# Two diffusion steps of a graph kernel: TensorE transposes against DMA transposes of 16-bit halves

## The edit

Both steps are written anew; the split of the work between engines and its order within a turn change.

- The weights are kept in two tiles instead of three, and after the cut they are scaled, split into a high and a low 16-bit half (ScalarE, VectorE) and transposed by one DMA transpose of 128x4096 16-bit values, instead of by TensorE in float32. The spread (and, in the first step, the product) is split and transposed in the same way, by 128x1024.
- All products are three 16-bit matmuls (high by high, high by low, low by high). The weight matrices are split at the start of a step.
- The first step also multiplies its product with the second step's U2 and stores the result in halves; the second step multiplies its weights with that and adds the outcome, so it has no projection of its product.
- Search: of 7 (before 8) evaluations in the first step ScalarE makes 4, of 12 in the second 7 (before 5); the first tile is searched like the others. GpSimd has 8 links for an evaluation, not 11, and VectorE two small instructions behind a pass, not three.
- In the first step ties are dealt with in the branch alone: the tie instruction and GpSimd's addition are gone from the ordinary path. In the second, VectorE marks them in a tile of its own and GpSimd adds this while VectorE takes the next row maxima and the outcome of the product from PSUM.
- The logits' matmuls alternate between the two halves of the rows of TensorE (keys and queries are held twice).
- The pipeline is one turn deeper (turns -2 to 17 instead of -1 to 16).

```diff
-HALVINGS = (8, 12)
-SCALAR_HALVINGS = (4, 5)
+HALVINGS = (7, 12)
+SCALAR_HALVINGS = (4, 7)
...
+def split_matmul(pe, out, left, right, first=True, final=True, chunks=range(KT)):
+    terms = [(a, b, k) for a, b in ((0, 0), (0, 1), (1, 0)) for k in chunks]
+    for n, (a, b, k) in enumerate(terms):
+        last = pe.matmul(out, left(a, k), right(b, k), start=first and n == 0, stop=final and n == len(terms) - 1)
+    return last
...
+    probs = m.f32(144, 2, N)
...
+    halves, tied = m.f16(168, 2, N), m.f32(168, N)
+    turned = m.f16(176, 2, 2 * NT, P)
...
+                if exists(t, -2):
+                    if first_step:
+                        sp.wait_ge(a_low, t - 1)
+                        wait(sp, h_done, t - 2)
...
+                        sp.dma_start_transpose(a_turned, a_halves.rearrange("p a n -> p (a n)")).then_inc(a_landed, 16)
...
+                    sp.wait_ge(p_low, t)
+                    wait(sp, product, t - 2)
...
+                    sp.dma_start_transpose(turned[:, 1 - lane, :, :], halves.rearrange("p a n -> p (a n)")).then_inc(p_turned, 16)
+                    sp.wait_ge(x_low, t)
+                    wait(sp, x_used, t - 1)
...
+                    sp.dma_start_transpose(x_turned, x_halves.rearrange("p a n -> p (a n)")).then_inc(x_landed, 16)
...
+                if not first_step and exists(t, -1):
+                    pool.wait_ge(refined, t)
+                    pool.tensor_tensor(spare, spare, tied, ALU.add).then_inc(added, 1)
...
+                for k in range(scalar_steps):
...
+                    pool.wait_ge(passed, passes(t + 1, k + 1))
+                    chain.link(pool.tensor_tensor(of(nxt, LACK), of(nxt, LACK), of(nxt, RELUS), ALU.subtract))
...
+                    chain.link(pool.tensor_scalar(of(nxt, LACK), of(nxt, LACK), 0.0, enough - lacking, ALU.is_le, ALU.mult))
+                    chain.link(pool.tensor_tensor(of(nxt, LACK), of(nxt, LACK), ratios[:, k + 1:k + 2], ALU.add))
+                    chain.link(pool.tensor_tensor(of(nxt, NEG_CUT), of(nxt, LACK), cut, ALU.mult))
...
+                if not first_step:
+                    if exists(t, peek):
+                        row_max(t + peek, 1 - lane)
+                    if exists(t, -2):
+                        finish_product(t)
+                if here:
+                    dve.wait_ge(searched, passes(t + 1, 0))
+                    search(scalar_steps, scalar_steps + 1)
+                if first_step and exists(t, -2):
+                    finish_product(t)
+                if exists(t, -1):
+                    low_of_probs(t)
+                if here:
+                    search(scalar_steps + 1, all_steps - 1)
+                if exists(t, -1):
+                    low_of_spread(t)
+                if first_step and exists(t, peek):
+                    row_max(t + peek, lane)
+                if here:
+                    search(all_steps - 1, all_steps)
+                    narrow_to_eight(chain, lane, e, target)
...
+                if exists(t, 1):
+                    act.wait_ge(maxed, t + 2)
+                    wait(act, refined, t)
+                    act.activation(e, ps_logits, ACT.Exp, bias=of(nxt, NEG_MAX), accum_out=of(nxt, TOTAL)).then_inc(exp_done, 1)
+                if exists(t, -1):
+                    act.wait_ge(refined if first_step else added, t)
+                    wait(act, p_turned, 16 * (t - 1))
+                    act.activation(halves[:, 0, :], spare, ACT.Copy, scale=AT_SCALE).then_inc(p_high, 1)
+                evaluate(0)
...
+            def multiply(t, lane):
+                pe.wait_ge(p_turned, 16 * (t + 1))
...
+                split_matmul(pe, ps_a, lambda a, j: turned[:, lane, a * NT + j, :], lambda b, j: mix[:, j, b, :],
+                             chunks=range(NT)).then_inc(product, 1)
...
+                if exists(t, -1):
+                    spread_rows(t - 1)
                 if exists(t, 2):
+                    make_logits(t + 2, lane)
+                if first_step and exists(t, -2):
+                    use_product(t - 2)
+                if exists(t, -1):
+                    multiply(t - 1, 1 - lane)
+                    use_spread(t - 1)
```

More of the change, by code:

```diff
@@ L130, in wait, with next_cut @@
         eng.wait_ge(sem, value)
-AT_SCALE = 1024.0
-SHARE_STEPS = 11
+AT_SCALE = 16384.0
+SHARES, SHARE_STEPS = 15, 11
 def halving(k):
     return math.exp(-SEARCH / 2 ** (k + 1))
+def next_cut(k, evaluations):
+    if k + 1 < evaluations:
+        return halving(k + 1) / halving(k), halving(k + 1)
+    return (1.0 + 1e-6) / halving(k), 1.0
 def tile_rows(t):
@@ L880, in sem @@
             return ctx.enter_context(nc.semaphore(f"E{s}_" + name))
[L882 to L893, removed]
@@ new lines, in diffuse @@
+        half_passed, passed, pool_chain, lacking_known = sem("half_passed"), sem("passed"), sem("pool_chain"), sem("lacking_known")
+        turn_ready = sem("turn_ready")
+        dve_chain, fallback, refined = sem("dve_chain"), sem("fallback"), sem("refined")
+        tie_found, added = sem("tie_found"), sem("added")
+        p_high, p_low, p_turned, product = sem("p_high"), sem("p_low"), sem("p_turned"), sem("product")
+        spread, x_high, x_low, x_landed, x_stored, x_used = (sem("spread"), sem("x_high"), sem("x_low"), sem("x_landed"), sem("x_stored"),
+                                                             sem("x_used"))
@@ L898, in diffuse @@
         ps_logits = m.bank(0, 4)
-        ps_t, ps_x, ps_z = [m.bank(4), m.bank(5)], m.bank(6), m.bank(7)
+        ps_x, ps_a, ps_z, ps_h = m.bank(4), m.bank(5), m.bank(6), m.bank(7)
         def turns(eng, turn):
[L904 to L918, removed]
+            for t in (-2, -1, 0, 1):
+                turn(t, t % 2)
+            with eng.Fori(0, 6) as g:
+                for k in range(2):
+                    turn(g * 2 + (k + 2), k)
+            for t in range(14, NT + 2):
+                turn(t, t % 2)
         def exists(t, ahead):
             return not isinstance(t, int) or 0 <= t + ahead < NT
+        peek = 2 if first_step else 1
@@ L924, in _, with passes, in_lane @@
+        def passes(tile, k):
+            return tile * scalar_steps + k
+        def in_lane(t, lane):
+            return t * 8 + (16 - 8 * lane)
         @block.sync
         def _(sp):
[L926 to L931, removed]
-                    if not first_step:
[L933 to L936, removed]
-                    if first_step:
[L938 to L949, removed]
@@ new lines, in load_q @@
+            def load_q(t, lane):
+                for part in range(2):
+                    sp.dma_start(q_ring[64 * part:64 * part + 64, lane, :], queries_of(q_in, t)).then_inc(q_landed[lane], 16)
+            known, copied = (slice(0, 64), slice(64, P)) if first_step else (slice(64, P), slice(0, 64))
+            sp.dma_start(keys[copied, :], keys[known, :]).then_inc(keys_in, 16)
+            load_q(0, 0)
+            load_q(1, 1)
+            sources = (u_a, u_b, u_c) if first_step else (u_a,)
@@ new lines, in low_of_mix, with halve @@
+            def low_of_mix(t):
+                dve.wait_ge(h_high, t - 1)
+                dve.tensor_tensor(h_halves[:, 1, :], ps_h, h_halves[:, 0, :], ALU.subtract).then_inc(h_low, 1)
+            def halve(chain, e, cut, target, k, new):
+                enough, lacking = next_cut(k, all_steps)
+                chain.link(dve.scalar_tensor_tensor(junk_dve, e, cut, e, ALU.is_gt, ALU.mult, accum_out=below))
+                chain.link(dve.tensor_scalar(keep, below, target, enough - lacking, ALU.is_ge, ALU.mult))
+                chain.link(dve.tensor_scalar(new, keep, lacking, cut, ALU.add, ALU.mult))
@@ new lines, in turn, with search @@
+            def turn(t, lane):
+                if isinstance(t, int) and t == -2:
+                    prepare()
+                if isinstance(t, int) and t < 0:
+                    if exists(t, peek):
+                        row_max(t + peek, (t + peek) % 2)
+                    if t == -1:
+                        split_weights()
+                    return
+                here = exists(t, 0)
+                e, target = probs[:, lane, :], of(lane, TARGET)
+                chain = Chain(dve, dve_chain, t * dve_links)
+                def search(first, last):
+                    for k in range(first, last):
+                        halve(chain, e, of(lane, CUT) if k == scalar_steps else hi, target, k, hi)
+                if not first_step:
+                    if exists(t, peek):
+                        row_max(t + peek, 1 - lane)
[17 more added lines that the diff above has]
+                    narrow_to_eight(chain, lane, e, target)
+                if first_step and exists(t, -2):
+                    low_of_mix(t)
+                if here:
+                    decide(t, chain, lane, e, target)
+                    assert chain.n == dve_links, (chain.n, dve_links)
@@ L1070, in refine @@
```

(231 more changed lines are left out.)

437 lines of the change are left out of this document (194 added, 243 removed).

## What the kernel has to compute

```python
def _adj_from_feats(Xa, W1, W2, W3):
    logits = (Xa @ W1) @ W2 @ (Xa @ W3).T
    order = jnp.argsort(-logits, axis=1)
    vals = jnp.take_along_axis(logits, order, axis=1)
    csum = jnp.cumsum(jax.nn.softmax(vals, axis=1), axis=1)
    k_i = jnp.sum(csum < P_TOP, axis=1) + 1        # smallest set of nodes with 90% of the mass
    keep = jnp.arange(n)[None, :] < k_i[:, None]
    masked = scatter_back(jnp.where(keep, vals, -jnp.inf), order)
    return jax.nn.softmax(masked, axis=1)

Z, Xf, Xa = 0, X, X
for s in range(STEPS):
    A = _adj_from_feats(Xa, W1, W2, W3)
    Xf = R @ Xf                                    # R: degree-normalised S + I
    Xa = A @ Xa
    Z = Z + (Xf @ U1s[s] + Xa @ U2s[s])
Y = X + Z                                          # then a layer norm
```

## Baseline

| | |
|---|---|
| median of 3 runs | 2902.26 us |
| the profiled execution's own time | 2902.11 us |
| its span in the trace | 2900.1 us |
| TensorE matmul busy | 2210.0 us (76%) |
| VectorE busy | 1857.3 us (64%) |
| ScalarE busy | 1302.4 us (45%) |
| GpSimd busy | 1046.6 us (36%) |
| mean DMA rate over the span | 40 GB/s |
| mean granted TensorE clock | 0.877 of full speed |

### One profiled run, no edit

The page is one execution under the profiler, slowest core; times in us unless marked ns, Lnnn a source line. Parts: engine busy times, 40 slices in busy tenths (PEclk is TensorE's granted clock), DMA queues, the critical chain, the costliest instruction groups (busy, mean ns, idle before and its releaser), DMA issues. The chain is left out here.

```text
span 2900.1 us, 32387 instructions
## 1 busy us (share of the span) xinstructions
PE 2210.0 (76%) x8779; PEld 973.8 (34%) x8779; DVE 1857.3 (64%) x3267; ACT 1302.4 (45%) x1485; POOL 1046.6 (36%) x1884
## 2 busy tenths in 40 slices
PE   4969999876578888887847787774677660798989
PEld 2522222234234444443413333332333330343434
DVE  3159999824687777677478868788776746613421
ACT  2447777613355566556234555543455412621200
POOL 0011111121255556555336556564655604001100
PEclk9979999988679999998957888886888885899999
DMA  5320000020100000000040000000000022503111
GB/s 197 115 70 0 30 30 0 0 98 33 38 15 22 25 20 20 21 24 20 23 154 8 8 13 12 8 16 1 16 8 8 15 83 110 231 0 97 27 29 40
DMA packets 67876, 122.19 MB, mean 42 GB/s; under 512 B 21704, under 2 KB 26696, under 8 KB 63624
## 3 DMA queue, kind: packets, MB, share of 16 engines
q1 hardware_dynamic: 64880, 119.11, 11.7%
q10 hardware_dynamic: 2848, 1.58, 0.2%
HBM read 86.00 MB, written 30.47 MB: 40 GB/s over the span
## 5 line engine op out<-in xcount | busy, mean ns | idle before, releaser
L1030 DVE SCALAR_TENSOR_TENSOR scratch<-arena 128x2048 int8<-128x2048 f32 x185 | 493.6, 2668 | 171.4 <-POOLq L997 171.2
L1207 ACT ACTIVATE scratch<-arena 128x2048 int8<-128x2048 f32 x135 | 270.0, 2000 | 418.7 <-POOLq L991 233.9
L528 DVE SCALAR_TENSOR_TENSOR arena<-arena,scratch 128x1024 f32<-128x1024 f32 x256 | 312.8, 1285 | 38.5 <-ACT arena L505 38.5
L505 ACT ACTIVATE arena<-arena,scratch 128x1024 f32<-128x1024 f32 x256 | 273.1, 1139 | 94.6 <-PE banks L577 84.5
L1297 PE MATMUL banks<-eye,arena 128*128 128x128 f32 x512 | 113.7, 381 | 238.8 <-POOL arena L972 235.0
L1210 ACT ACTIVATE scratch<-arena 128x2048 int8<-128x2048 f32 x135 | 269.7, 1998 | 2.6
L571 PE MATMUL banks<-arena,scratch 128*64 128x512 f32 x1024 | 240.7, 609 | 33.2 <-DVE arena L528 26.5
L1309 PE MATMUL banks<-arena 128*128 128x512 f32 x512 | 236.9, 611 | 0.8 <-ACT arena L1236 0.6
L1317 PE MATMUL banks<-arena 128*128 128x512 f16 x1024 | 229.3, 383 | 0.0
L1274 PE MATMUL banks<-arena 64*128 64x512 f32 x256 | 146.1, 720 | 78.2 <-ACT arena L1215 50.7
L972 POOL TENSOR_TENSOR arena<-arena 128x2048 f32<-128x2048 f32 x32 | 180.1, 5627 | 46.2 <-DVE arena L1101 41.7
(11 more groups left out here) (268 smaller groups left out, 3726.7 us busy)
## 6 DMA issues: line engine op xcount, KB each, us to landing
arena<-in_adj_t SPq DMA_DIRECT2D x16, 1024.0 KB, 4.8
arena<-in_adj SPq DMA_DIRECT2D x16, 1024.0 KB, 7.4
arena<-u_rows SPq DMA_DIRECT2D x4, 2048.0 KB, 9.5
x_rows<-arena SPq DMA_DIRECT2D x8, 1024.0 KB, 4.3
y_rows<-arena SPq DMA_DIRECT2D x32, 256.0 KB, 2.0
arena<-x_rows SPq DMA_DIRECT2D x2, 4096.0 KB, 18.2
arena<-in_x SPq DMA_DIRECT2D x4, 1024.0 KB, 14.2
arena<-in_x SPq DMA_DIRECT2D x1, 4096.0 KB, 16.1
```

Of the source, the lines that this page charges most:

```text
L505: act.activation(weights[:, slot * 4 + q, :], u_all[r % 2][:, q, :], ACT.Exp, bias=bias).then_inc(exp_done, 1)
L528: dve.scalar_tensor_tensor(w, w, d_at(m.dst_floor, t, quad * 4 + q), m.adj_t[:, t, half * HALF:(half + 1) * HALF], ALU.max, ALU.mult).then ...
L1030: chain.link(dve.scalar_tensor_tensor(junk_dve, e, old, e, ALU.is_gt, ALU.mult, accum_out=below))
L1207: act.activation(junk_act, probs[nxt], ACT.Sign, bias=of(nxt, NEG_CUT), accum_out=of(nxt, SIGNS)).then_inc(half_passed, 1)
```

## On the chip

Run time went down by 2.6%.

The changed kernel takes 2828.52 us (median of 4 runs, 2826.71 to 2830.97) against 2901.81 us before: a ratio of 0.9744, 95% interval 0.9727 to 0.9761. It is faster, but by 73 us where 157 were forecast, and its time lies just above the range (2670 to 2825).

A forecast was written before the change was run, and what follows sets the result against it. The prediction held neither step bound by one engine, but by waits between engines: 2902 - 88 (first step) + 25 (deeper pipeline) - 80 (second step) - 10 (tail) = 2749 us. It forecast 2745 us, between 2670 and 2825.

The forecast's parts named there:

- The second step was to take 47 us a tile: Second diffusion step: seven ScalarE evaluations with exp and the new high half make 47 us a tile, saving 80 us in all.
- GpSimd's shorter chain: Second step's search: fewer GpSimd links cut ScalarE's wait, so an evaluation takes about 6.3 us in all.
- A shorter tail: Second step: its tail, without the second projection, saves 10 us.
- The first step was to take 34.5 us a tile: First diffusion step: 34.5 us a tile instead of about 40, so 16 tiles save 88 us.
- the loop that sets the pace: First step: the loop through exp, two halves, the large transpose (8 to 12 us) and the multiply takes about 33 us.
- The other bound: First step: VectorE's own work takes 30 us a tile, beside a loop of about 33 us.
- The deeper pipeline: Whole kernel: the deeper pipeline gives back about 25 us of the first step's saving.
- The strongest way to the other side: First step: the large transpose takes 25 us, the loop 48 us a tile, the kernel about 2965 us; slower had chance 0.09.

## Afterwards

### Why the prediction was right in sign and wrong in size

The main cause: the second step is paced by one serial chain on ScalarE and GpSimd, and the change made that chain longer. ScalarE makes seven evaluations of the search instead of five (one is two ScalarE passes over a tile, then eight small GpSimd instructions that give the next cut), with GpSimd's tie addition behind them. The step got 70 us slower (924.9 to 994.5), which took back half of the 143 us that the first step won. With ScalarE making five of the twelve evaluations again, and nothing else changed, a tile of that step takes 46.5 us instead of 56.6, the step 824.5 us and the kernel 2658 us instead of 2828.5.

- **The second step was to take 47 us a tile instead of 52, which saves 80.** This step failed: it takes 56.6. The sum had exp, the new high half and seven evaluations at 6.3 us (which with passes of 2.0 us is 48, not 47) and no term for the tie addition. In the trace exp, the high half and an evaluation take 2.0, 1.8 and 6.6 us (46.4 us from the first evaluation to the next exp), 50.2 in all, 2 us above 48; but between exp and the high half ScalarE waits another 6.5 us for GpSimd's addition. I had left it out, since the program places it beside VectorE's row maxima. In GpSimd's program it stands behind the search of the next tile, though, and this ends 18 us after the ties are marked. With the addition moved to VectorE that wait was gone and the kernel took 2772.8 us.
- **GpSimd's shorter chain was to cut an evaluation to about 6.3 us.** The size nearly held on the mean (6.6), but not for that reason alone. Where VectorE makes no passes an evaluation takes 5.6 us; beside them it takes up to 10.7, since a GpSimd instruction on one value a partition then lasts 2.2 us instead of 0.19 and ends with VectorE's pass. The Trainium skill ("SBUF — State Buffer", section "SBUF: two separate sides") says that VectorE and GpSimd share a pair of ports, which the instruction that starts first holds to its end, where a VectorE operation with two SBUF inputs meets a GpSimd operation that reads SBUF; the trace agrees (2.18 us inside a pass of 2.35 us). With the addition on VectorE the kernel won 56 us and not the 98 I then expected: ScalarE's later evaluations waited 3.2 us each for GpSimd instead of 2.6.
- **A shorter tail was to save 10.** The second step's first store came 15.7 us later after its start than before.
- **The first step was to take 34.5 us a tile, which saves 88.** Right in kind, too small: it takes 30.7 us, 9.4 less than before. I put the transpose and the multiply into the loop that sets the pace, with 8 to 12 us for the transpose. It lands in 6.7 us, and doing it twice costs only 0.9 us a tile there. The other bound, 30 us of VectorE's own work, was high too: VectorE is busy 24 us a tile (239 of 300 us). What holds the first step now is several engines close together: TensorE is busy 93% between 900 and 1200 us, and a GpSimd addition put back costs 3.7 us a tile. How the other 5.7 us divide between TensorE's transposes, ScalarE's copies of them out of PSUM, the float32 matmuls and VectorE's fourth pass was not tried.
- **The deeper pipeline was to give back about 25.** In the first step it cost nothing that shows: outside the 15 intervals it has 94 us (554.2 - 15 x 30.7) where it had 96. In the second, which is deeper too, it may be in the 15.7 us above; the two were not separated. Taken together they were put at +15 and came to about +13.
- **The strongest way to the other side was a transpose of 25 us.** It did not happen. The step that did get slower was the other one, for a reason that I had not listed.

In sum the first step's tiles were to save 88 us and saved 141 (15 x 9.4), the second's were to save 80 and cost 54 (15 x 3.6). The two errors have opposite signs: without the first, the kernel would have taken about 2881 us. That it came out only 3.5 us above the range is luck: the second step was forecast the wrong way.

### What to carry to other kernels

When work is moved to an engine that is "mostly idle", follow the serial chain that it joins, not its busy share: ScalarE was busy 60% of the second step and, with GpSimd, still set the pace. An instruction that is meant to run in another engine's shadow stands behind its own engine's earlier work (here it started 18 us late), so look where that engine is in its program at that moment. Giving two of a search's steps back to VectorE was worth 170 us here, on top of the 73 us of the whole rewrite.

### What the runs showed of the hardware

- A DMA transpose of 128x4096 16-bit values lands in 6.7 us and one of 128x1024 in 3.1: 0.79 MB more in 3.6 us, about 218 GB/s. The Trainium skill ("Advanced Engine Details and Errata", section "X-Bar Transpose (TRN2)") expects 350 to 400 GB/s a core; for transfers of this size the measurement decides.
- Four float32 matmuls of 64 rows took 3.70 us on one half of TensorE's rows and 1.99 us when they alternated between the halves, at a granted clock of 0.99 to 1.00.
- GpSimd's addition of two 128x2048 float32 tiles took 4.5 us beside VectorE's work on PSUM and 6.2 us where it started 0.5 us into a VectorE pass of 2.35 us over SBUF: 1.7 us more, about what was left of that pass.
